# The last feed-forward of a two-layer decoder: gate and up products as float32r products of high and low parts

**Profile.** How to read it: one execution, slowest core, us unless ns; L and a number is a source line. 1 busy time by engine, 2 the same in 40 slices (tenths; PEclk the granted TensorE clock), 3 DMA queues, 4 the chain that set the end, 5 groups by cost and what they waited for, 6 DMA issues and landing times. The chain is left out here.

```text
span 3029.5 us, 58607 instructions
## 1 busy us (share of the span) xinstructions
PE 2867.5 (95%) x21366; PEld 2106.4 (70%) x21366; DVE 2386.7 (79%) x5069; ACT 1983.0 (65%) x3574; POOL 1499.4 (49%) x2051
## 2 busy tenths in 40 slices
PE   5899999999999998979999897999999999999998
PEld 3666666666666666769999665777777777777776
DVE  4788888888888886536666595688999989998886
ACT  5788888888888885346666442556555665565553
POOL 4577777767777765234444561134333433343332
PEclk7999999999999999989999998999999999999999
DMA  8878788877777775464444354644544444544430
GB/s 158 159 115 116 114 116 117 122 118 112 114 111 111 110 103 88 149 206 136 131 145 155 109 187 121 143 87 78 83 82 83 71 80 83 85 71 69 64 52 19
DMA packets 303536, 331.01 MB, mean 109 GB/s; under 512 B 36534, under 2 KB 280102, under 8 KB 303248
## 3 DMA queue, kind: packets, MB, share of 16 engines
q1 hardware_dynamic: 288848, 303.19, 54.6%
q0 software_dynamic: 6144, 15.68, 2.2%
q10 hardware_dynamic: 8256, 8.39, 0.9%
HBM read 110.60 MB, written 65.08 MB: 58 GB/s over the span
## 5 line engine op out<-in xcount | busy, mean ns | idle before, releaser
L655 DVE TENSOR_REDUCE xa_mx<-bank 128x2 f32<-128x512 f32 x1024 | 663.6, 685 | 156.4 <-PE bank L645 149.8
L734 ACT ACTIVATE xa_p<-bank 128x512 f32<-128x512 f32 x1024 | 567.8, 600 | 280.9 <-PE bank L724 260.5
L753 PE MATMUL bank<-xa_p,xa_v 128*32 128x256 f32 x4096 | 270.4, 388 | 4.6 <-DVE xa_p L743 3.8
L1085 ACT ACTIVATE xa_p<-bank 128x384 f32<-128x384 f32 x512 | 230.9, 496 | 65.4 <-PE bank L1073 61.9
L1094 POOL TENSOR_SCALAR_AFFINE_SELECT xa_p<-xa_p 128x256 f32<-128x256 f32 x512 | 204.7, 424 | 81.7 <-ACT xa_p L1085 81.3
L645 PE MATMUL bank<-xa_ks,xa_qs 96*128 96x256 bf16 x1024 | 189.0, 276 | 30.1 <-DMA xa_qs<-xa_pq 16.3
L743 DVE TENSOR_SCALAR xa_p<-xa_p 128x1024 f32<-128x1024 f32 x256 | 184.1, 740 | 26.6 <-ACT xa_p L734 26.5
L2064 DVE TENSOR_TENSOR ex_hl<-ex_h,ex_hh 128x512 fp32r<-128x512 f32 x128 | 88.8, 694 | 145.3 <-ACT ex_h L2057 145.0
L1766 POOL TENSOR_TENSOR fp_v<-fp_v,fp_p 128x1408 f32<-128x1408 f32 x31 | 98.6, 3180 | 210.3 <-DVE fp_v L1757 210.3
L724 PE MATMUL bank<-ex_w,xa_ks 99*128 99x256 bf16 x1024 | 187.2, 275 | 6.5 <-ACT xa_p L734 1.3
L724 PE MATMUL bank<-xa_qs,xa_ks 99*128 99x256 bf16 x1024 | 173.3, 274 | 19.8 <-DMA xa_qs<-xa_row 13.1
(11 more groups left out here) (320 smaller groups left out, 7575.7 us busy)
## 6 DMA issues: line engine op xcount, KB each, us to landing
ex_w<-ra_parts SPq DMA_DIRECT2D x384, 128.0 KB, 4.6
xa_ks<-xa_pk SPq DMA_DIRECT2D x384, 128.0 KB, 4.7
ex_w<-in_L_ffn_W SPq DMA_DIRECT2D x32, 1024.0 KB, 5.3
xa_qs<-xa_pq SPq DMA_DIRECT2D x192, 128.0 KB, 6.6
ex_w<-xa_pq SPq DMA_DIRECT2D x192, 128.0 KB, 4.3
ra_x<-in_x SPq DMA_DIRECT2D x32, 256.0 KB
xa_ctx<-in_ctx_t SPq DMA_DIRECT2D x64, 128.0 KB
queue<-zeros ACTq DMA_DIRECT2D x4, 2048.0 KB, 11.1
```

The source lines that it names most:

```text
L655: c.nc.vector.tensor_reduce(c.xa.row_max[:, :, n], halves(c.banks[2 + n % 2]), AX.X, ALU.max).then_inc(s.max_taken, 1)
L734: c.nc.scalar.activation(c.xa.p_beside[:, n // 2 % 4, :, n % 2, :], halves(c.banks[n % 2]), ACT.Exp, scale=SCALE).then_inc(s.exp, 1)
L753: m = c.nc.tensor.matmul(bank[WIDE * quad:WIDE * quad + WIDE, at + q0:at + S], v[:, kc, 4 * g + quad, :], p(4 * g + quad, kc), start=(kc = ...
L1085: c.nc.scalar.activation(c.xa.p_after[:, n // 2 % 4, n % 2, 0:S + P], c.banks[n % 2][:, 0:S + P], ACT.Exp, scale=1.0 / math.sqrt(2.0 * DH) ...
```

**Old kernel.**

| | value |
|---|---|
| median of three runs | 3028.0 us |
| the profiled execution's own time, its span | 3031.25 us, 3029.5 us |
| TensorE busy (matmul), share of the span | 2867.5 us, 95% |
| VectorE busy | 2386.7 us, 79% |
| ScalarE busy | 1983.0 us, 65% |
| GpSimd busy | 1499.4 us, 49% |

**Reference program.**

```python
    def fp4_linear(x, w):          # w_gate, w_up: (704, 256); w_down: (256, 704)
        xq = fp4_quant_dequant(x)  # blocks of 16: a 4-bit value times the block's scale
        wq = fp4_quant_dequant(w)
        return jnp.einsum('bsk,nk->bsn', xq, wq)
    gate = fp4_linear(x, w_gate)
    y = fp4_linear(x, w_up)
    h = jax.nn.silu(gate) * y
    return fp4_linear(h, w_down)
...
x = x + _L1_xattn_ref(_layernorm(x, axis=-1), ctx_768, L1_xattn_Wq, L1_xattn_Wk, L1_xattn_Wv, L1_xattn_Wo)
x = x + _L1_ffn_ref(_layernorm(x, axis=-1), L1_ffn_w_gate, L1_ffn_w_up, L1_ffn_w_down)
```

**Patch.**

- Gate and up weights, and the transposed input, are held as two float32r tiles each: the high part (a copy rounded to float32r) and the low part (the whole less the high part).
- A gate or up tile is now the sum of three products (high by high, high by low, low by high), six float32r matmuls in place of two float32 ones.
- The weights' low parts are eight subtractions on VectorE at the end of `phase_c`. The input's low part takes, for each item, a second copy on ScalarE and a subtraction on GpSimd.
- To hold the new tiles, others are put into memory that is free at the time; silu now writes into the tile of the hidden values, which VectorE multiplies in place.
- In `phase_e` every piece of every engine has another slot, so the order of the pieces on each engine differs. The slots of the attention are left out of the diff here.

```diff
--- before.py
+++ after.py
...
-    x.xn, x.xn_t = c.sb(f"xa{layer}_xn", [P, TC, D]), c.sb(f"xa{layer}_xnt", [P, KC, S])
+    x.xn = c.sb(f"xa{layer}_xn", [P, TC, D])
+    if layer:
+        x.xn_t = c.w2[1][:, TC * FI:TC * FI + KC * S].rearrange("p (k s) -> p k s", k=KC)
+    else:
+        x.xn_t = c.sb("xa0_xnt", [P, KC, S])
...
-    f.gate_w, f.up_w, f.down_w = c.sb("ff_wg", [P, KC, FI]), c.sb("ff_wu", [P, KC, FI]), c.sb("ff_wd", [P, FC, D])
+    f.gate_w, f.up_w = ((c.sb(f"ff_w{n}h", [P, KC, FI], F32R), c.sb(f"ff_w{n}l", [P, KC, FI], F32R)) for n in "gu")
+    f.down_w = c.sb("ff_wd", [P, FC, D])
...
-    c.bank_out[bank] = (s.copied, n + 1)
+    c.bank_out[bank] = (s.low, n + 1) if n < 8 else (s.copied, n + 1)
+
+
+def dve_weights_low(c, n):
+
+    f, s = c.ff, c.ff.ws
+    high, low = (f.gate_w, f.up_w)[n // 4]
+    k, (lo, hi) = n // 2 % 2, ((0, 4 * P), (4 * P, FI))[n % 2]
+    c.dve.wait_ge(s.copied, n + 1)
+    c.nc.vector.tensor_tensor(low[:, k, lo:hi], c.banks[6 + n % 2][:, 0:hi - lo], high.bitcast(F32)[:, k, lo:hi],
+                              ALU.subtract).then_inc(s.low, 1)
...
-        dst, k = (f.gate_w, f.up_w)[n // 4], n // 2 % 2
+        dst, k = (f.gate_w, f.up_w)[n // 4][0], n // 2 % 2
...
-    r.x, r.y = c.sb("ex_x", [P, QC, D]), c.sb("ex_y", [P, QC, D])
+    spare = slice(HALF, HALF + QC * D)
+    r.x, r.y = (t[:, spare].rearrange("p (q n) -> p q n", q=QC) for t in (c.ff.wide.v, c.ff.wide.power))
...
-    r.high, r.low = c.ring("ex_hh", LAG + 1, [P, CAP], F32R), c.ring("ex_hl", LAG + 1, [P, CAP], F32R)
+    r.high, r.low = ([t.rearrange("p k n -> p (k n)")[:, n * CAP:(n + 1) * CAP] for n in range(2)] + c.ring(f"ex_h{i}", LAG - 1, [P, CAP], F32R)
+                     for i, t in enumerate((c.ff.gate_w[1], c.ff.up_w[1])))
...
+    c.act.wait_ge(c.ex.s.w1_low, PIECES)
...
+    for n in range(8):
+        dve_weights_low(c, n)
...
-    r.q, r.out, r.weight = c.ring("sa_q", 2, [P, KC, G * P]), c.ring("sa_out", 2, [P, G, D]), c.ring("sa_p", 2, [P, G, P])
+    r.q = [c.w1[0][:, n * KC * G * P:(n + 1) * KC * G * P].rearrange("p (k s) -> p k s", k=KC) for n in range(2)]
+    r.out, r.weight = c.ring("sa_out", 2, [P, G, D]), c.ring("sa_p", 2, [P, G, P])
...
-    f.out, f.xn, f.xn_t = c.ring("fe_o", 2, [P, TC, D]), c.sb("fe_xn", [P, TC, D]), c.sb("fe_xnt", [P, KC, S])
+    f.out, f.xn, f.xn_t = c.ring("fe_o", 2, [P, TC, D]), c.sb("fe_xn", [P, TC, D]), (c.sb("fe_xnth", [P, KC, S], F32R), c.sb("fe_xntl", [P, KC, S], F32R))
...
-    f.gate, f.hid_t = c.sb("fe_g", [P, TC, FI]), c.sb("fe_ht", [P, FC, S])
+    f.hid_t = c.sb("fe_ht", [P, FC, S])
...
 def dve_e_normed(c, b):
     s, f = c.ff.s, c.ff
+    c.dve.wait_ge(s.xn_t, b)
...
-    c.bank_out[bank] = (s.xn_t, b + 1)
+    c.bank_out[bank] = (s.xn_whole, b + 1)
 
 
 def act_e_xn_t(c, bank, b):
     s = c.ff.s
     c.act.wait_ge(s.turned, b + 1)
     c.act.wait_ge(s.up, 4 * b)
-    c.nc.scalar.activation(c.ff.xn_t[:, :, :], halves(c.banks[bank]), ACT.Copy).then_inc(s.xn_t, 1)
+    c.nc.scalar.activation(c.ff.xn_t[0][:, :, :], halves(c.banks[bank]), ACT.Copy).then_inc(s.xn_high, 1)
+
+
+def act_e_xn_whole(c, bank, b):
+
+    s = c.ff.s
+    c.act.wait_ge(s.turned, b + 1)
+    c.act.wait_ge(s.quant, 10 * b + 5)
+    c.nc.scalar.activation(c.ff.xn[:, :, :], halves(c.banks[bank]), ACT.Copy).then_inc(s.xn_whole, 1)
+
+
+def pool_e_xn_low(c, b):
+    s, f = c.ff.s, c.ff
+    c.pool.wait_ge(s.xn_high, b + 1)
+    c.pool.wait_ge(s.xn_whole, b + 1)
+    c.nc.gpsimd.tensor_tensor(f.xn_t[1][:, :, :], f.xn[:, :, :], f.xn_t[0].bitcast(F32)[:, :, :], ALU.subtract).then_inc(s.xn_t, 1)
 
 
 def hidden_matmuls(c, bank, w, n):
 
     tc, cols = n // 2, slice(n % 2 * HALF, (n % 2 + 1) * HALF)
-    for k in range(KC):
-        m = c.nc.tensor.matmul(c.banks[bank][:, 0:HALF], c.ff.xn_t[:, k, tc * P:(tc + 1) * P], w[:, k, cols],
-                               start=(k == 0), stop=(k == KC - 1))
+    for i, (a, b) in enumerate(((0, 0), (0, 1), (1, 0))):
+        for k in range(KC):
+            m = c.nc.tensor.matmul(c.banks[bank][:, 0:HALF], c.ff.xn_t[a][:, k, tc * P:(tc + 1) * P], w[b][:, k, cols],
+                                   start=(i + k == 0), stop=(i + k == 3))
     return m
...
-    c.act.wait_ge(s.hid, 4 * (b - 1) + n + 1)
-    c.nc.scalar.activation(c.ff.gate[:, tc, cols], c.banks[n % 2][:, 0:HALF], ACT.Silu).then_inc(s.silu, 1)
+    c.act.wait_ge(s.hid_quant, 10 * (b - 1) + 5)
+    c.nc.scalar.activation(c.ff.hid[:, tc, cols], c.banks[n % 2][:, 0:HALF], ACT.Silu).then_inc(s.silu, 1)
...
-    c.nc.vector.tensor_tensor(f.hid[:, tc, cols], c.banks[n % 2][:, 0:HALF], f.gate[:, tc, cols], ALU.mult).then_inc(s.hid, 1)
+    c.nc.vector.tensor_tensor(f.hid[:, tc, cols], c.banks[n % 2][:, 0:HALF], f.hid[:, tc, cols], ALU.mult).then_inc(s.hid, 1)
...
-ROUND_E = dict(pe=232, dve=31, act=136, pool=7, sp=21)
+ROUND_E = dict(pe=116, dve=31, act=102, pool=8, sp=35)
...
 def pe_phase_e(c):
     period = ROUND_E["pe"]
-    for n in range((B - 1) * period + 1189):
-        for b in at(n, (225, 261, 457, 477, 485, 653, 693, 718, 721, 797, 937, 977), B + AHEAD):
+    for n in range((B - 1) * period + 627):
...
-        for b, _ in due(n, period, (736,)):
+        for b, _ in due(n, period, (400,)):
             pe_e_turn(c, 6, b)
-        for b, k in due(n, period, (872, 888, 904, 940)):
+        for b, k in due(n, period, (460, 476, 482, 502)):
             pe_e_gate(c, b, k)
-        for b, k in due(n, period, (920, 928, 944, 952)):
+        for b, k in due(n, period, (490, 492, 496, 508)):
             pe_e_up(c, b, k)
...
-        for b, k in due(n, period, (1164, 1168, 1180), B - 1):
+        for b, k in due(n, period, (614, 616, 620), B - 1):
             pe_e_turn_hidden(c, 2 + k % 2, b, k)
-        for b, _ in due(n, period, (1188,), B - 1):
+        for b, _ in due(n, period, (626,), B - 1):
             pe_e_down(c, 7, b)
...
-        for b, _ in due(n, period, (113,)):
+        for b, _ in due(n, period, (119,)):
             dve_e_normed(c, b)
-        for b, k in due(n, period, (142, 143, 145, 146), B - 1):
+        for b, k in due(n, period, (146, 148, 149, 151), B - 1):
             dve_e_hidden(c, b, k)
-        for b, _ in due(n, period, (147,), B - 1):
...
-        for b, _ in due(n, period, (480,)):
+        for b, _ in due(n, period, (384,)):
             act_e_xn_t(c, 6, b)
-        for b, k in due(n, period, (556, 564, 568, 588)):
+            act_e_xn_whole(c, 6, b)
+        for b, k in due(n, period, (435, 438, 447, 459)):
             act_e_silu(c, b, k)
-        for b, k in due(n, period, (720, 728, 732), B - 1):
...
+        for b, _ in due(n, period, (31,)):
+            pool_e_xn_low(c, b)
```

More of the change, by code:

```diff
@@ L1810, in raw_weights @@
     s.turned, s.copied = c.sem("weightsT"), c.sem("weights_t")
+    s.low = c.sem("weights_low", 8)
     for raw in f.raw[0:2]:
@@ L2594, in setup_feed_forward @@
     s.ln, s.pow, s.quant = c.sem("fe_ln"), c.sem("fe_pow"), c.sem("fe_fp4")
-    s.turned, s.xn_t = c.sem("fe_xnT"), c.sem("fe_xnt")
+    s.turned, s.xn_t, s.xn_high, s.xn_whole = (c.sem("fe_xn" + n) for n in ("T", "t", "h", "w"))
     s.gated, s.silu, s.up, s.hid = (c.sem("fe_" + n) for n in ("gated", "silu", "up", "hid"))
@@ L2826, in sp_e_last_out @@
         c.nc.sync.dma_start(rows[:, tc, :], c.ff.out[par][:, tc, :]).then_inc(s.out_there[par], 16)
-ROUND_E = dict(pe=232, dve=31, act=136, pool=7, sp=21)
+ROUND_E = dict(pe=116, dve=31, act=102, pool=8, sp=35)
 def pe_phase_e(c):
     period = ROUND_E["pe"]
-    for n in range((B - 1) * period + 1189):
-        for b in at(n, (225, 261, 457, 477, 485, 653, 693, 718, 721, 797, 937, 977), B + AHEAD):
+    for n in range((B - 1) * period + 627):
+        for b in at(n, (147, 149, 257, 267, 281, 345, 379, 387, 405, 469, 501, 503), B + AHEAD):
@@ L2836, in pe_phase_e @@
             pe_late_keys(c, 7, b)
-        for b in at(n, (229, 253, 393, 481, 486, 673, 689, 717, 719, 953, 973, 1017), B + AHEAD):
+        for b in at(n, (159, 169, 249, 271, 287, 367, 375, 383, 397, 479, 511, 521), B + AHEAD):
             pe_late_values(c, 5, b)
-        for b, _ in due(n, period, (128,), first=AHEAD + LATE):
+        for b, _ in due(n, period, (92,), first=AHEAD + LATE):
             pe_xa_keys(c, 7, c.wx, B + b)
-        for b, _ in due(n, period, (80,)):
+        for b, _ in due(n, period, (68,)):
@@ L2842, in pe_phase_e @@
             pe_xa_turn(c, 6, B + b)
-        for b, _ in due(n, period, (140,)):
+        for b, _ in due(n, period, (82,)):
             pe_xa_queries(c, 6, c.wx, B + b)
-        for b, _ in due(n, period, (156,), first=AHEAD + LATE):
+        for b, _ in due(n, period, (122,), first=AHEAD + LATE):
             pe_xa_values(c, 7, c.wx, B + b)
-        for b, k in due(n, period, (284, 288, 316, 324, 340, 344, 364, 376, 384, 404, 412, 420, 428, 432, 444, 448)):
+        for b, k in due(n, period, (182, 186, 196, 202, 204, 214, 218, 222, 226, 230, 234, 236, 242, 246, 252, 254)):
@@ L2848, in pe_phase_e @@
```

(113 more changed lines are left out.)

**Outcome.** Run time went up by 0.51%.

The changed kernel takes 3044.9 us, the median of 7 runs (3040.24 to 3052.67), where the one before took 3028.47 us (7 runs beside them): a ratio of 1.0051, 95% interval 1.004 to 1.0062. It is slower by about 16 us; the forecast was 77 us faster. The profiled execution spans 3044.0 us.

A forecast was written before the change was run, and what follows sets the result against it. TensorE bounds the last phase, then VectorE; 31 periods of 2.5 us save 78 us, the last item perhaps 2, against up to 3 for subtractions: 3028 - 77 = 2951 us, 8 times in 10 between 2930 and 2984.

The forecast's parts named there:

- GpSimd would get one subtraction more and had room for it: Last phase: GpSimd gets one subtraction, about 1.2 us, and with 150.45 us busy of 400 has room.
- TensorE falls by 3.2 us an item: Last phase, gate and up: 48 passes at 7.6 us replace 32 at 10.8, leaving TensorE about 30.1 us an item.
- The price of a float32r pass, 0.16 us: Gate and up: a 352-column pass costs about 0.16 us, judged from the expert layer's starts at 256 and 512 columns.
- An item takes 33.3 us: Last phase before the change: 192 exponentials in 400 us, 16 an item, make 12 items of 33.3 us each.
- VectorE needs 30.2 us and becomes the limit; 30.8 us an item: Last phase: VectorE's 30.2 us becomes the limit; with a little mutual waiting an item takes 30.8 us, 2.5 us less.
- Up to 3 us ahead of the next phase: Ahead of the next phase: eight VectorE subtractions following the transposed weights cost up to 3 us.
- The way to a slower kernel: Last phase: longer input chain, in-place hidden tile and new order cause mutual waits; 33.6 us an item, about 3040 us; slower 0.04.

**Why the prediction was wrong.**

The forecast was 77 us faster, the result 16 us slower, 93 us apart. Two steps failed. The gain on TensorE was taken far too large; this is the larger part, about 60 us: even without the cause named next the kernel is only 17 us faster. The other turned the rest into a loss, 33 us, and it is one that the forecast had looked at and put aside. It said that GpSimd would get one subtraction more and had room for it. It had room, but its instructions hold up VectorE's.

In the changed kernel VectorE's normalising of the feed-forward's input takes 774 ns where it took 406 (twice an item of 256 rows), the last addition of the fp4 rounding of the hidden values 2713 where it took 1626, a small scaling 489 where it took 218; that is 2.1 us an item on an engine that has little slack left. TensorE then stands idle 0.80 us an item for the VectorE result behind the held addition, a wait that its matmuls don't have in the kernel before. With a single piece on GpSimd put one place earlier in its order (the low part of the queries, ahead of the small power instruction of the normalising) the first two fell back to 412 and 1625 ns, TensorE's wait was gone, the item went from 34.36 to 33.27 us, and the time from 3044.9 to 3011.8 us. So the products with all they bring made the kernel 17 us faster (0.9944 of before, 0.9923 to 0.9964), and the place of one GpSimd instruction took 33 us.

- **"TensorE falls by 3.2 us an item."** Mis-sized: it is 1.1 us. The forecast took the busy time of the gate and up groups, 126.3 us, as their cost. Busy time is the union of records, and each matmul's record lasts past the start of the next instruction's; where tiles alternate with other matmuls, the tail is counted to the tile and costs nothing. From start to start a tile of 352 columns took 1.19 us before and 1.05 after. The price of a float32r pass, 0.16 us, was right (pairs start 0.32 us apart), but the first pair of a tile takes 0.40. Over an item: 32 passes of 0.298 us against 48 of 0.175.
- **"An item takes 33.3 us."** It was 33.85: 192 exponentials in 400 us are not exactly 12 items, since the window cuts items at both ends. The start of one instruction in 21 items gives it to 0.01 us.
- **"VectorE needs 30.2 us and becomes the limit; 30.8 us an item."** Not reached. By the true item VectorE was busy for 30.66 us, with about 0.85 us of short gaps between dependent steps: 31.5 us. With the hold-ups it is 33.4. With two thirds of the gate and up matmuls left out and nothing moved, the item still took 33.30 us; this is about what VectorE allowed. With the move as well it was 32.56 us and the time 2985 us, while one hold-up of about 1 us had come back. In the kernel with all its products and the move, TensorE was still the busier one (393.89 of 400 us against 371.65).
- **"Up to 3 us ahead of the next phase."** This term held. The normalising of the self-attention's first rows starts at 1714.51 us where it was 1710.31, 4.2 us later, but 1.8 us of that had come in before the subtractions: the expert layer's last addition starts at 1697.97 us where it was 1696.13. From that addition to the normalising it is 16.5 us where it was 14.2, 2.4 us more. The eight subtractions run between 1700.50 and 1709.11 us, each pair behind a copy.
- **The way to a slower kernel.** The forecast named waits between TensorE and VectorE, 33.6 us an item and 3040 us. The time came near (3045), in part by luck, for the trigger was another. VectorE waited for TensorE less than before (11.1 us in 400 where it was 25.1); but TensorE did wait for VectorE, 9.6 us in 400 that were not there before, behind an instruction that GpSimd held up, and not for the longer chain or the in-place tile. The two engines do act together: leaving out two thirds of the gate and up matmuls gave 33.30 us an item, taking away the two large hold-ups 33.27, and with both present it is 34.36. The new order by itself doesn't explain the result: with the new products the kernel took 3011.8 us in the new order with the one piece moved and 3014.5 in the old order. With the float32 product it does cost something, 34.89 us an item against 33.85 in the old order.

The sum that fits the runs: by its starts TensorE has 1.1 us an item less to do, 34 us over 31 items. Of it 0.58 us, 18 us in all, arrived in the new order with the two large hold-ups gone, and 0.53 us in the old order. The two hold-ups then lengthened the item by 1.09 us, to 0.51 us over before.

How the hold-up works is shown by who starts first. Where GpSimd's subtraction started 0.04 us ahead of the addition, VectorE's instruction took 1.09 us more and GpSimd's its usual 1.27; where VectorE started 0.74 us ahead, its addition took 1.62 and GpSimd's subtraction 2.02 us. Each time the second ends about as late as if it had waited for the first to end and had then run alone: that would be 1.23 + 1.62 = 2.85 us (2.71 measured) and 0.88 + 1.27 = 2.15 us (2.02). The Trainium skill, page "SBUF — State Buffer", section "Who interferes with whom", says that VectorE instructions with two inputs in SBUF contend with GpSimd instructions that read SBUF, and VectorE instructions in a mode that uses two ports (a tensor_scalar, which the scalings and the normalising here are, can enter it) with GpSimd too; the two engines share a port pair, and whoever issues first has it for the whole instruction. A VectorE instruction with one input outside such a mode doesn't contend. This case's traces agree: an addition of two SBUF tensors and two kinds of scaling were held, and a reduction with one input (1620 ns, both before and after) was not, though a GpSimd instruction started beside it at 2417.72 us, while it ran from 2416.70 to 2418.32 us, and another had been under way when it began. The same section says that the order of issue decides who blocks, and the two runs above show it (2713 and 1270 ns against 1625 and about 2030).

Left open: what keeps TensorE, with the one piece moved, at 33.27 us an item where its starts foretell about 32.7. Its waits there are many and short, 0.1 to 0.5 us at a switch between kinds of matmul, and their tails hide in the busy time; they weren't taken apart. So the 0.5 us an item that the smaller matmul work should have given and didn't is measured, but not explained.

**What to carry to other kernels.**

An engine with idle time is not free to take work: ask beside which instructions of the limiting engine its new and moved instructions will run, and which will start first; check the mean duration of each group of the limiting engine before and after, as a longer mean with the same shape was a meeting here, and one place in an order cured the two large ones. Then look whether another busy engine has to wait behind the held instruction: TensorE did in the changed kernel, 0.80 us an item. Price matmuls from start to start, never by the busy time of their group. And take the length of a repeated item from the first and last start of an instruction that comes once an item.

**What the runs showed of the hardware.**

- A VectorE addition of two SBUF tensors (128x1408) takes 1.62 us unheld and 2.71 us when a GpSimd subtraction of 1.27 us started 0.04 us before it; when the addition starts 0.74 us first it keeps 1.62 us and the subtraction takes 2.02. A VectorE subtraction of 128x512 took 1.48 us in place of 0.68 beside a GpSimd instruction of 2.59 us that had started 1.65 us earlier.
- With GpSimd's subtraction starting 0.77 us ahead, in the run with two thirds of the gate and up matmuls left out and the low part of the queries put earlier, both were long (1.88 and 2.59 us). It had started while VectorE's step before the addition, a scaling (2423.01 to 2423.91 us), was running.
- A float32r pass of 128x352 starts 0.16 us after the one before within a tile, a float32 pass 0.30 us; three products of two chunks in float32r cost 1.05 us where one in float32 cost 1.19 (granted clock 1.00 in both).
